# Order of the bf16 and fp32 products in the transposed scores of a decoder layer

## The edit

In the steps `t1` and `tx` the four bf16 products are issued first and open the accumulation in each bank (`start=True`). The four fp32 products follow and close it (`stop=True`), and the last of them carries the step's signal. Waits, operands, banks and the order of the steps are as before.

```diff
                     for j in range(4):
-                        mm(tile(i, step, j)[:], flat(keys[rows(j), n]), query[rows(j), n, :], start=True, stop=False)
+                        mm(tile(i, step, j)[:], flat(minus[rows(j), n]), mT[x][rows(j), :], start=True, stop=False)
                     for j in range(4):
-                        last = mm(tile(i, step, j)[:], flat(minus[rows(j), n]), mT[x][rows(j), :],
+                        last = mm(tile(i, step, j)[:], flat(keys[rows(j), n]), query[rows(j), n, :],
                                   start=False, stop=True)
```

## The computation

```python
# Nystrom attention
sim1 = einsum('bhid,bhjd->bhij', q, k_l)      # 512 positions x 64 landmark keys
sim2 = einsum('bhid,bhjd->bhij', q_l, k_l)
sim3 = einsum('bhid,bhjd->bhij', q_l, k)      # 64 landmark queries x 512 keys
attn1, attn2, attn3 = softmax(sim1), softmax(sim2), softmax(sim3)
out = attn1 @ (pinv(attn2, 6 iterations) @ (attn3 @ v))
# cross attention
scores = einsum('bhqd,bhkd->bhqk', Q, K) / 4  # 512 positions x 64 context keys
scores = where(mask == 0, -1e9, scores)
ctx = softmax(scores) @ V
```

## Baseline

| | before |
|---|---|
| median of 3 runs | 1443.07 us (1442.46 to 1445.51) |
| span of the profiled execution | 1444.1 us |
| DVE busy | 1028.2 us (71%) |
| ACT busy | 666.8 us (46%) |
| POOL busy | 569.6 us (39%) |
| `minus` by `mT` (L1465), one product | 374 ns |
| keys by queries (L1463), one of two records of a product | 625 ns |

### Profiler output for the unedited kernel

How to read it: one execution, slowest core, us unless ns; L and a number is a source line. 1 busy time by engine, 2 the same in 40 slices (tenths; PEclk the granted TensorE clock), 3 DMA queues, 4 the chain that set the end, 5 groups by cost and what they waited for, 6 DMA issues and landing times.

```text
span 1444.1 us, 54637 instructions
## 1 busy us (share of the span) xinstructions
PE 1406.6 (97%) x24180; PEld 927.0 (64%) x24180; DVE 1028.2 (71%) x2162; ACT 666.8 (46%) x1202; POOL 569.6 (39%) x799
## 2 busy tenths in 40 slices
PE   8998999999999999999999999999999999989988
PEld 6755566675666667666665766666675666756555
DVE  1576877868677786868778676786867678588661
ACT  1432554545445454544545355354535435533432
POOL 5324253353525335352433525244342524413522
PEclk9998999999999999999999999999999999999999
DMA  7102010111001010100101001010100101000102
GB/s 274 62 5 75 2 52 17 37 32 37 24 10 51 18 37 31 37 25 9 51 17 38 25 26 35 16 38 31 37 24 12 49 17 37 24 11 5 35 29 81
DMA packets 40540, 53.25 MB, mean 37 GB/s; under 512 B 9698, under 2 KB 30450, under 8 KB 40306
## 3 DMA queue, kind: packets, MB, share of 16 engines
q1 hardware_dynamic: 31602, 41.37, 9.0%
q10 hardware_dynamic: 8704, 8.39, 1.7%
HBM read 37.16 MB, written 12.59 MB: 34 GB/s over the span
## 4 chain that ended last, share of the span: by engine, by line
PE 92%; DVE 5%; issue 2%; POOL 1%; ACT 0%; DVEq 0%; POOLq 0%; ACTq 0%
PE bank L1226 44%; PE bank L1244 8%; PE bank L1476 7%; PE bank L1254 6%; PE bank L1463 5%; PE bank L1431 2%; PE bank L1372 2%; PE bank L1325 2%; PE bank L1304 2%; PE bank L1234 2%; PE bank L1444 2%; PE bank L1361 2%; PE bank L1339 1%; PE bank L1465 1%; PE bank L1422 1%
## 5 line engine op out<-in xcount | busy, mean ns | idle before, releaser
L686 POOL TENSOR_TENSOR b<-ut,eye 128x256 f32<-128x256 f32 x192 | 136.4, 730 | 349.7 <-DVE ut L1066 320.2
L1096 DVE TENSOR_REDUCE m<-bank 128x8 f32<-128x512 f32 x128 | 82.3, 682 | 69.3 <-PE bank L1431 69.3
L1226 PE MATMUL bank<-xnT_a,wqkv 128*128 128x512 f32 x256 | 123.9, 607 | 0.0
L1226 PE MATMUL bank<-xnT_c,w1e 128*128 128x512 f32 x256 | 119.8, 604 | 0.0
L1226 PE MATMUL bank<-w2e,hT 128*128 128x256 f32 x512 | 117.9, 384 | 0.9 <-ACT hT L911 0.9
L1122 DVE RECIPROCAL oT_x<-bank 128x256 f32<-128x256 f32 x64 | 107.5, 1723 | 15.1 <-PE bank L1476 15.0
L1122 DVE RECIPROCAL oT<-bank 128x256 f32<-128x256 f32 x64 | 111.9, 1750 | 3.3 <-PE bank L1476 3.3
L1226 PEld LDWEIGHTS bank<-w2e,hT 128*128 128x128 f32 x512 | 94.9, 190 | 16.1 <-issue 1.7
L845 ACT ACTIVATE az<-bank 128x320 f32<-128x320 f32 x192 | 69.3, 401 | 76.2 <-PE bank L1244 73.6
L864 ACT ACTIVATE pT_x<-bank,neg_bias 128x512 f32<-128x512 f32 x128 | 78.0, 689 | 51.2 <-PE bank L1465 51.2
L1057 DVE SCALAR_TENSOR_TENSOR wb<-bank,eye 128x256 f32<-128x256 f32 x192 | 72.9, 413 | 34.7 <-PE bank L1244 34.6
(11 more groups left out here) (223 smaller groups left out, 3167.6 us busy)
## 6 DMA issues: line engine op xcount, KB each, us to landing
x_in<-in_x SPq DMA_DIRECT2D x16, 512.0 KB, 3.6
w1e<-in_W SPq DMA_DIRECT2D x16, 512.0 KB, 3.6
w2e<-w2o SPq DMA_DIRECT2D x16, 512.0 KB, 3.6
out<-base ACTq DMA_DIRECT2D x32, 256.0 KB, 2.2
row_e<-w2o_row SPq DMA_DIRECT2D x16, 128.0 KB, 4.2
hT<-in_W2T SPq DMA_DIRECT2D x2, 512.0 KB, 5.7
pT_x<-in_ctxT SPq DMA_DIRECT2D x1, 1024.0 KB
w2o<-hT SPq DMA_DIRECT2D x2, 512.0 KB
```

The costliest lines, as they stand in the source:

```text
L686: return g.tensor_tensor(b7[:, q, :], ut[:, q, :], eye[28 if it else 7][:].unsqueeze(1) .broadcast_to([P, 4, LM]), ALU.subtract).then_inc( ...
L1096: return v.tensor_reduce(m[x][:, :, j, 2 * k:2 * k + 2], tile(i, ("s" + x, k), j)[:].rearrange("p (t h c) -> p t h c", t=T, h=2), AX.X, AL ...
L1226: last = mm(dst, lhsT, rhs, start=(k == 0), stop=(k == len(pairs) - 1))
```

## Forecast, written ahead of the run

TensorE was taken to bound the kernel, busy 1406.6 of 1444.1 us. Over 64 steps the lower-end saving of 0.08 us each gave 5.1 us, of which 92% on its chain, 4.7 us: 1438.4 us predicted, range 1435.5 to 1442.0.

## Timing with the edit

Change in run time: -0.43%.

| | before | after |
|---|---|---|
| median of 6 runs each | 1442.84 us (1441.34 to 1445.51) | 1437.40 us (1436.42 to 1438.33) |
| ratio | 1 | 0.9957 [0.9946, 0.9968] |
| span of the profiled execution | 1444.1 us | 1435.7 us |
| one step `t1` or `tx`, median of 64 | 1.287 us | 1.183 us |

What follows compares the result with a forecast made beforehand.

Steps and rivals of the forecast that it cites:

- That TensorE sets the time and a shorter step moves everything forward: Whole kernel: TensorE, busy 1406.6 of 1444.1 us, works in program order, so a shorter step moves everything behind it forward.
- The saving was read from the third softmax's step of the same kind: Third softmax's transposed scores, already bf16 first: 0.22 + 0.99 = 1.21 us against 1.29, so 0.08 to 0.11 us saved per step.
- The low end that was taken, 0.08: Lower end of the 0.08 to 0.11 us saving per step, taken as 5.1 us over 64 steps.
- The cut by the 92% share of the chain: Of the 5.1 us over 64 steps, only the 92% on TensorE's chain was counted: 4.7 us.
- The place of the saving: Hand-over at the step's close: bf16 costs 0.33 us closing, 0.22 before fp32; fp32 could hold at 0.96.
- The strongest way to the other side: Closing fp32 group delays the next step's weights, above all with 64-row tiles: step 1.34 us, kernel 1446.3; slower by over 0.2%: 0.04.
- That ScalarE would start no later: ScalarE reads the banks after the last product in either order, so it should start earlier by the step's saving.

## Looking back

### Why the prediction came out right, and where its reading missed

The main cause is TensorE's first weight load in the 64 transposed-score steps. In 62 of them the products change there from another tile shape to 32 rows, and the load is not hidden behind the step before. With fp32 products first it leaves 105 ns open, with bf16 products first 11 ns, and the longer fp32 load (181 ns against 92) then runs under the bf16 products. The step fell from 1.287 to 1.183 us, the 64 steps together gave 6.0 us, and the kernel went from 1442.84 to 1437.40 us, 5.4 us less (4.6 to 7.8 by the interval). 1438.4 us was predicted.

- **That TensorE sets the time and a shorter step moves everything forward** held. 60 of these steps move all that follows by about 0.10 us, from the first batch row to the last, and TensorE holds 92% of the last chain before and after. Two steps gained only 0.004 us, since the next step waits for VectorE until the same time behind their start in both kernels.
- **The saving was read from the third softmax's step of the same kind**, which already ran bf16 first (1.21 us against 1.29). That was the right way to price the change: 0.08 to 0.11 us were read, 0.104 was measured. It came out well although the mechanism was misread, because it compares whole steps. The low end that was taken, 0.08, was too small. The cut by the 92% share of the chain is not how a saving is lost: a step that lies on the chain gives all of it, one whose successor waits gives nothing (2 of 64). Taken together these gave 4.7 us where the steps gave 6.0 and the medians 5.4.
- **The place of the saving was read wrongly.** The prediction said that a bf16 group costs 0.33 us when it closes a step and 0.22 when fp32 follows, and that the fp32 group costs the same in both orders. That is a saving at the close. With one bf16 group added to the step that multiplies by zeros, so that the roles could be split, a kernel in which bf16 both opened and closed had steps of 1.399 us. With fp32 closing it was 1.399 too, and with fp32 opening 1.503. Opening decides, closing does not. Where, in the last of these, one such step ran straight into another without a change of tile shape, the fp32 loads ran 0.17 us ahead, the opening fp32 group took 0.858 us and the closing bf16 group 0.216, as in the middle of a step.
- **Why 0.96 and 0.33 misled.** Each is a group's own time plus the price of its place:

| group | in the middle | opening | closing |
|---|---|---|---|
| fp32 | 0.858 us | 0.963 us | 0.957 us |
| bf16 | 0.216 us | 0.226 us | 0.314 to 0.324 us |

  Closing costs either kind 0.10 to 0.11 us; opening costs fp32 0.105 and bf16 0.010. The fp32 group paid for the opening before and for the closing after, and so seemed to cost the same 0.96.
- **That the open time belongs to the fp32 loads, and is no fixed price of fp32 as the first product,** was shown by small bf16 products put ahead of the old order. With 64 columns the step was 1.298 us, with 256 columns 1.297: the fp32 group gave back what the opener took (0.942 and 0.861 us) while its weights loaded.
- **The strongest way to the other side**, an fp32 group at the end that holds back the next step's weights and takes 1.12 us, did not happen: it took 0.957, also ahead of steps with 64-row tiles.
- **That ScalarE would start no later** held. In one step of the first softmax its exponential began 1.40 us behind the step's start in the kernel before (590.11 to 591.51), and 1.33 us in the kernel after (586.00 to 587.33).

The 0.6 us between the steps' 6.0 and the medians' 5.4 lie inside the interval. What is not settled is another thing: in kernels with the added bf16 group the times of whole kernels did not show such a gain clearly (1457.8 us with fp32 opening, 1455.9 and 1455.2 with bf16 opening), though the step was 0.104 us shorter. The profiled execution with bf16 opening and closing lost 6.3 us elsewhere, to lower granted clocks and to stalls that the profile puts down to nothing. Whether the change or chance brought these was not shown.

### What to carry to other kernels

Where a step changes TensorE's tile shape and holds products of both types in one accumulation, open it with the bf16 ones: their load is the one that lies open, and the fp32 load hides behind them. In the one place where two such steps met with neither a change of shape nor a wait, the fp32 loads ran ahead too, and there an fp32 opener cost nothing extra (0.858 us). To price an order of groups, read a group's time by its place (opening, middle, closing), not one number for each group, and look for a step of the kernel that already has the new order. Where the gain is 0.1 us a step, read the steps in the trace: one stretch of 3.4 us at 1.2 GHz moved a whole execution by 1.6 us.

### What the runs showed of the hardware

- Between two steps with products of 128 by 128 tiles the next step's weights load 0.21 us ahead, across a semaphore wait that has already been met. Where the tile shape changes, the load and the product start together: in the kernel before the load was more than 0.04 us ahead in 494 of 519 changes of group without a change of shape, and in 1 of 792 with one.
- Such a change costs about 0.10 us at the end of the old shape, whatever the type (0.957 against 0.858 us for fp32, 0.324 against 0.216 for bf16), and on top the part of the next load that lies open: 105 ns for fp32, 11 ns for bf16. Between two such steps of one shape neither was paid (0.216 us for the closing bf16 group, 0.858 for the opening fp32 group).
- Four bf16 products of 256 columns ahead of the fp32 ones cost 0.01 us a step over the old order (1.297 against 1.287 us), no more than four of 64 columns did (1.298).
